# Transposing the split maxima of an attention kernel on VectorE in 32 by 32 blocks in place of a TensorE transposition and a copy

### Which function is being tuned?

```python
def attention(x, wq_w, wq_b, wk_w, wk_b, wv_w, wv_b, wo_w, wo_b):
    q = (x @ wq_w.T + wq_b).reshape(b, t, H, HD)          # H = 32, HD = 16
    k1 = (x @ wk_w.T + wk_b)                              # one head for all
    v1 = (x @ wv_w.T + wv_b)
    scores = jnp.einsum('bqhd,bkd->bhqk', q, k1) / jnp.sqrt(jnp.float32(HD))
    scores = jnp.where(causal, scores, -jnp.inf)
    weights = jax.nn.softmax(scores, axis=-1)
    attn = jnp.einsum('bhqk,bkd->bqhd', weights, v1).reshape(b, t, H * HD)
    return attn @ wo_w.T + wo_b

def ffn(x, w_gate, w_up, w_down):
    h = jax.nn.silu(oct_ternary_linear(x, w_gate)) * oct_ternary_linear(x, w_up)
    return oct_ternary_linear(h, w_down)

xn = layernorm(x)
out = x + attention(xn, ...) + ffn(xn, ...)
```

### What was edited?

The maxima are turned by one VectorE instruction that transposes each 32 by 32 block by itself, directly behind the split. The 32 columns of the split parts (2 parts x 16 query blocks) and the 4 x 32 partitions (4 heads x 32 queries) make exactly four such blocks, so a head's rows stay within its 32 partitions. The turned maxima now lie on 128 partitions with 32 elements each, where they lay on 32 partitions with 128 each, and the store to device memory is written for that. TensorE's transposition, VectorE's copy out of its bank and the three waits on `mt_read` are gone.

```diff
--- before.py
+++ after.py
@@ -51,7 +51,6 @@
 NU = len(UNITS)
 FREE = [-1, 1, 0, 2, 3]
 VISITS = [(0,), (1, 2), (3, 4)]
-TURN_BANKS = [7] + [4] * (NG - 1)
 VISIT_AT = [{2: 0, 4: 1, 7: 2}] + [{0: 0, 3: 1, 6: 2}] * (NG - 1)
 
 
@@ -60,7 +59,7 @@
 EARLY = 2
 MDT_AT = {6: (0, 3), 7: (3, 6), 8: (6, 9), 9: (9, MF)}
 ROWS_AT = {10 + 2 * (len(VISITS) * g + v): (g, v) for g in range(EARLY) for v in range(len(VISITS))}
-MAXIMA_EARLY = {17: 0}
+
 BY_ACT = ((3,), (2, 3), (2, 3))
 BUILT = [sum(DC - len(by) for by in BY_ACT[:w]) for w in range(4)]
 BUILT_ACT = [sum(len(by) for by in BY_ACT[:w]) for w in range(4)]
@@ -76,7 +75,7 @@
             DOWN_AT.setdefault((3 * j + step, s), []).append((2 * j + odd, m))
 DOWN_STEPS = 3 * NT // 2
 DOWN_ADDED = {3 * j + a: (2 * j + b - 1, n) for j in range(NT // 2) for a, b, n in ((1, 1, 2), (3, 2, 0))}
-MAXIMA_AT = 3
+
 SUMS_AT = 3
 SUMS_BANK = 6
 OUT_BANK = 7
@@ -187,7 +186,7 @@
         maskq = sb("maskq", [P, 2 * QB], BF16)
         negm = sb("negm", [P, 2, NQ])
         mparts = sb("mparts", [P, 2, 2, NQ], FP16)
-        mrows = sb("mrows", [2 * NQ, 2, P], FP16)
+        mrows = sb("mrows", [P, 2, QB], FP16)
         rden = sb("rden", [P, 2, NB])
         ps = ctx.enter_context(nc.psum_tensor("ps", [P, 8, 512], FP32))
         q_dram = nc.dram_tensor("q_parts", [2, D, TOK], FP16, kind="Internal").ap()
@@ -225,7 +224,7 @@
         mrow_st = [sem("mrow_st0"), sem("mrow_st1")]
         mrow_ld = [sem("mrow_ld0"), sem("mrow_ld1")]
         rows_ready, rows_used, m1_ready, mparts_ready = sem("rows_ready"), sem("rows_used"), sem("m1_ready"), sem("mparts_ready")
-        mt_ready, mt_read, cols_ready, exp_ready = sem("mt_ready"), sem("mt_read"), sem("cols_ready"), sem("exp_ready")
+        mrows_ready, cols_ready, exp_ready = sem("mrows_ready"), sem("cols_ready"), sem("exp_ready")
         sel_ready, pv_ready, turned_ready, rden_ready, mean_ready, attnT_ready = (
             sem("sel_ready"), sem("pv_ready"), sem("turned_ready"), sem("rden_ready"), sem("mean_ready"), sem("attnT_ready"))
         o_ready, y_ready, y_out = sem("o_ready"), sem("y_ready"), sem("y_out")
@@ -273,9 +272,8 @@
                         .rearrange("(h d) t -> d h t", d=HD)).then_inc(stack_ld[g % 2], 16)
 
             def load_maxima(g):
-                sp.wait_ge(mt_read, g + 1)
-                sp.dma_start(m_dram[g].rearrange("h r (s q) -> (r s) h q", q=QB),
-                             mrows[:, g % 2, :].rearrange("s (h q) -> s h q", h=GH)).then_inc(mrow_st[g % 2], 16)
+                sp.wait_ge(mrows_ready, g + 1)
+                sp.dma_start(m_dram[g].rearrange("h r (s q) -> (h r s) q", q=QB), mrows[:, g % 2, :]).then_inc(mrow_st[g % 2], 16)
                 sp.wait_ge(mrow_st[g % 2], 16 * (g // 2 + 1))
                 sp.dma_start(qstack[BANDS:ROWS, (g % SLOTS) * GW:(g % SLOTS + 1) * GW].rearrange("r (h x) -> r h x", h=GH),
                              m_dram[g].rearrange("h r x -> r h x")).then_inc(mrow_ld[g % 2], 16)
@@ -766,18 +764,18 @@
             def split_maxima(g):
                 dve.wait_ge(rows_used, NU * (g + 1))
                 if g >= 2:
-                    dve.wait_ge(mt_ready, g - 1)
+                    dve.wait_ge(mrows_ready, g - 1)
                 flat = negm[:, g % 2]
                 nc.vector.tensor_scalar(mparts[:, g % 2, 0, :], flat, 1.0 / MROW, None, ALU.mult).then_inc(m1_ready, 1)
                 dve.wait_ge(m1_ready, g + 1)
                 nc.vector.scalar_tensor_tensor(out=mparts[:, g % 2, 1, :], in0=flat, scalar=1.0 / MROW, in1=mparts[:, g % 2, 0, :],
                                                op0=ALU.mult, op1=ALU.subtract).then_inc(mparts_ready, 1)
 
-            def copy_maxima(g):
-                dve.wait_ge(mt_ready, g + 1)
+            def turn_maxima(g):
+                dve.wait_ge(mparts_ready, g + 1)
                 if g >= 2:
                     dve.wait_ge(mrow_st[g % 2], 16 * (g // 2))
-                nc.vector.tensor_copy(mrows[:, g % 2, :], ps[0:2 * NQ, TURN_BANKS[g], 0:P // 2].bitcast(FP16)).then_inc(mt_read, 1)
+                nc.vector.transpose(mrows[:, g % 2, :], mparts[:, g % 2].rearrange("p a s -> p (a s)")).then_inc(mrows_ready, 1)
 
             def turn_sums(g):
                 dve.wait_ge(pv_ready, g + 1)
@@ -809,8 +807,7 @@
                             maxima(g, n)
                         if v == len(VISITS) - 1:
                             split_maxima(g)
-                    if B * m + b in MAXIMA_EARLY:
-                        copy_maxima(MAXIMA_EARLY[B * m + b])
+                            turn_maxima(g)
 
             dve.wait_ge(xb_ready, NT)
             dve.wait_ge(q_ready, B * DC)
@@ -824,8 +821,6 @@
                     add_down(down_added[0])
                 if k > DOWN_STEPS:
                     add_output(k - DOWN_STEPS - 1)
-                if k + 1 < NG:
-                    copy_maxima(k + 1)
                 if rows:
                     maxima(k + EARLY, 1)
                     maxima(k + EARLY, 2)
@@ -838,6 +833,7 @@
                     maxima(k + EARLY, 4)
                 if rows:
                     split_maxima(k + EARLY)
+                    turn_maxima(k + EARLY)
                 if k and k % 2 == 0:
                     turn_means(k // 2 - 1)
             for t in range(TT, NT):
@@ -1002,8 +998,6 @@
                     pe.wait_ge(stack_ld[g % 2], 16 * COPIES * len(PAIRS) * (g // 2 + 1))
                 if NU * g + FREE[n] > 0:
                     pe.wait_ge(rows_used, NU * g + FREE[n])
-                if g == 1 and n == 2:
-                    pe.wait_ge(mt_read, 1)
                 first, blocks = UNITS[n]
                 bank = 4 * (g < EARLY) + first
                 for a, col in blocks:
@@ -1025,15 +1019,6 @@
                                                     start=False, stop=True, skip_group_check=True)
                 last.then_inc(rows_ready, 1)
 
-            def turn_maxima(g):
-                pe.wait_ge(mparts_ready, g + 1)
-                if g:
-                    pe.wait_ge(exp_ready, NBLK * (g - 1) + MAXIMA_AT)
-                else:
-                    pe.wait_ge(rows_used, NU)
-                nc.tensor.transpose(ps[0:2 * NQ, TURN_BANKS[g], 0:P // 2].bitcast(FP16),
-                                    mparts[:, g % 2].rearrange("p a s -> p (a s)"), ident16[:]).then_inc(mt_ready, 1)
-
             def scores_by_column(g, s):
                 kc, t = BLOCKS[s]
                 if g == 0 and s == 0:
@@ -1043,8 +1028,6 @@
                     pe.wait_ge(mrow_ld[g % 2], 16 * (g // 2 + 1))
                 if g or s >= 2:
                     pe.wait_ge(exp_ready, NBLK * g + s - 1)
-                if s == MAXIMA_AT + 1 and g + 1 < NG:
-                    pe.wait_ge(mt_read, g + 2)
                 at_k = (g // GB) * T + kc * P
                 qs = qstack[0:ROWS, (g % SLOTS) * GW:(g % SLOTS + 1) * GW].rearrange("r (h q) -> r h q", h=GH)
                 nc.tensor.matmul(ps[:, 4 + s % 2, :].rearrange("p (h q) -> p h q", h=GH), kstack[:, at_k:at_k + P],
@@ -1093,8 +1076,6 @@
                         g, v = ROWS_AT[B * m + b]
                         for n in VISITS[v]:
                             scores_by_row(g, n)
-                    if B * m + b in MAXIMA_EARLY:
-                        turn_maxima(MAXIMA_EARLY[B * m + b])
 
             for k in range(NG + 1):
                 for s in range(NBLK):
@@ -1103,8 +1084,6 @@
                     if k + EARLY < NG and s in VISIT_AT[k]:
                         for n in VISITS[VISIT_AT[k][s]]:
                             scores_by_row(k + EARLY, n)
-                    if k + 1 < NG and s == MAXIMA_AT:
-                        turn_maxima(k + 1)
                     if k and s == SUMS_AT:
                         weighted_sums(k - 1)
                     for tile, m in DOWN_AT.get((k, s), []):
```

### What did one profiled run look like?

How to read it: one execution, slowest core, us unless ns; L and a number is a source line. 1 busy time by engine, 2 the same in 40 slices (tenths; PEclk the granted TensorE clock), 3 DMA queues, 4 the chain that set the end, 5 groups by cost and what they waited for, 6 DMA issues and landing times.

```text
span 304.0 us, 8584 instructions
## 1 busy us (share of the span) xinstructions
PE 295.1 (97%) x3605; PEld 140.7 (46%) x3605; DVE 197.8 (65%) x397; ACT 178.5 (59%) x301; POOL 104.2 (34%) x145
## 2 busy tenths in 40 slices
PE   8998999999999999989999999999999999999994
PEld 3995444445544444434444444444444444434431
DVE  4777897544456656657688778867886878721124
ACT  1557968976433332565866577656865676566410
POOL 6220014667344444432432234232431244222210
PEclk9999999999999999979999999999999999999999
DMA  7970003456000000002112221122212220110103
GB/s 217 388 273 2 0 2 106 154 163 199 19 2 2 0 3 5 0 4 72 40 49 62 74 71 31 49 73 71 56 39 59 72 60 17 40 38 1 37 34 138
DMA packets 22295, 20.71 MB, mean 68 GB/s; under 512 B 6128, under 2 KB 19184, under 8 KB 22256
## 3 DMA queue, kind: packets, MB, share of 16 engines
q1 hardware_dynamic: 21392, 19.60, 20.5%
q10 hardware_dynamic: 864, 0.56, 0.7%
HBM read 15.69 MB, written 4.46 MB: 66 GB/s over the span
## 4 chain that ended last, share of the span: by engine, by line
PE 91%; ACT 3%; issue 3%; DVE 1%; POOL 0%; POOLq 0%; DVEq 0%
PE ps L960 25%; PE ps L989 12%; PE ps L1050 12%; PE ps L1061 11%; PE ps L1077 7%; PE ps L1022 6%; PE ps L868 5%; PE ps L878 5%; PE ps L1014 3%; PE ps L852 2%; ACT mgu L580 1%; PE ps L860 1%; ACT early L580 1%; PE ps L975 1%; PE ps L1034 1%
## 5 line engine op out<-in xcount | busy, mean ns | idle before, releaser
L762 DVE TENSOR_REDUCE negm<-ps 128x2 f32<-128x512 f32 (+7 forms) x128 | 88.9, 743 | 13.1 <-PE ps L1022 13.1
L960 PE MATMUL ps<-xhl,mgu 128*128 128x512 f16 (+1 forms) x352 | 78.2, 379 | 0.0
L580 ACT ACTIVATE mgu<-ps,escale 128x512 f32<-128x512 f32 x80 | 53.2, 687 | 28.2 <-PE ps L1050 28.1
L580 ACT ACTIVATE early<-ps,escale 128x512 f32<-128x512 f32 x80 | 53.0, 686 | 27.3 <-PE ps L1050 27.1
L1050 PE MATMUL ps<-raw,kstack 66*128 66x512 f16 x160 | 60.7, 385 | 1.7 <-ACT early L580 0.7
L960 PEld LDWEIGHTS ps<-xhl,mgu 128*128 128x128 f16 (+1 forms) x352 | 34.3, 100 | 39.4 <-issue 1.5
L989 PE MATMUL ps<-mdT,hbuf 128*128 128x512 f16 (+1 forms) x176 | 52.5, 383 | 0.0
L398 POOL TENSOR_SCALAR_AFFINE_SELECT mgu<-mgu 128x512 f32<-128x512 f32 x32 | 20.4, 637 | 56.2 <-ACT mgu L580 55.9
L398 POOL TENSOR_SCALAR_AFFINE_SELECT early<-early 128x512 f32<-128x512 f32 x32 | 20.4, 637 | 53.6 <-ACT early L580 53.5
L378 POOL TENSOR_TENSOR hbuf<-hid,hbuf 128x512 f16<-128x512 f32 (+1 forms) x22 | 25.7, 1169 | 35.2 <-ACT hbuf L535 35.2
L729 DVE SCALAR_TENSOR_TENSOR gated<-ps,sig 128x512 f32<-128x512 f32 (+1 forms) x22 | 15.2, 691 | 27.5 <-ACT sig L528 27.5
(11 more groups left out here) (113 smaller groups left out, 300.0 us busy)
## 6 DMA issues: line engine op xcount, KB each, us to landing
raw<-q_parts SPq DMA_DIRECT2D x128, 64.0 KB, 2.4
q_parts<-hbuf SPq DMA_DIRECT2D x8, 256.0 KB, 2.4
out<-x_sb SPq DMA_DIRECT2D x8, 256.0 KB, 2.1
early<-wqT SPq DMA_DIRECT2D x4, 256.0 KB, 6.8
x_sb<-x SPq DMA_DIRECT2D x2, 512.0 KB, 9.1
wo_sb<-woT SPq DMA_DIRECT2D x1, 1024.0 KB, 12.6
raw<-wg SPq DMA_DIRECT2D x1, 680.0 KB, 8.1
raw<-wu SPq DMA_DIRECT2D x1, 680.0 KB, 7.9
```

The source lines that it names most:

```text
L580: nc.scalar.activation(dst, ps[:, 4 + s % 2, :].rearrange("p (h q) -> p h q", h=GH), ACT.Exp, scale=escale[:, 0:1]).then_inc(exp_ready, 1)
L762: last = nc.vector.tensor_reduce(negm[:, g % 2, 2 * a:2 * a + 2], ps[:, bank:bank + 2, col:col + keys], axis=AX.X, op=ALU.max, negate=True)
L960: last = nc.tensor.matmul(ps[0:rows, bank, :], w[:, c, m * P:m * P + rows], xh[:, c, t], start=c == 0 and h == 0, stop=c == DC - 1 and h == 1)
```

### What were the times without the change?

| | |
|---|---|
| time, median of 3 runs | 305.67 us (304.8 to 306.53) |
| time of the profiled execution | 305.75 us |
| span of the profiled execution | 304.0 us |
| TensorE (PE) busy | 295.1 us, 97% |
| VectorE (DVE) busy | 197.8 us, 65% |
| ScalarE (ACT) busy | 178.5 us, 59% |
| GpSimd (POOL) busy | 104.2 us, 34% |
| chain that ended last, by engine | PE 91%, ACT 3%, issue 3%, DVE 1% |
| VectorE idle before its copy of the turned maxima (L780) | 15.2 us, 14 times, until TensorE's L1034 |
| granted TensorE clock, 127.9 to 137.4 us (most of step 0) | 0.82 |
| granted TensorE clock, 137.4 to 147.0 us | 1.00 |

### What happened to the run time?

Run time stayed within half a per cent, down by 0.35%.

The changed kernel took 305.06 us (median of 22 runs, 303.81 to 305.73) against 306.20 us for the kernel before, timed beside it. The ratio is 0.9965, with a 95% interval of 0.9950 to 0.9981: about 1.1 us faster. A second set of 12 runs gave 304.91 us against 306.30 us and a ratio of 0.9969 (0.9950 to 0.9988). The profiled execution of the changed kernel took 303.81 us, that of before 305.75 us.

The account below looks back on a forecast made before the run. TensorE, busy 97% of the span, was taken to set the time. Savings of 0.4 + 0.2 + 0.6 = 1.2 us led to a forecast of 304.4 us, with a range of 302.9 to 305.5 us.

Parts of the forecast that it names:

- the transposition costs TensorE almost nothing in the steps: Attention steps on TensorE: 14 removed transpositions save 0.03 us each, 0.4 us together, though the chain charges 0.16 us each.
- The transposition among the hidden-layer matmuls: TensorE, hidden-layer matmuls: removing the one transposition there was estimated to save 0.2 us.
- The stall of step 0: Step 0 on TensorE: without the 0.40 us wait for the copy, the score matmul can go 0.6 us earlier.
- The lowered clock: Step 0: the shorter stall might avoid the slow clock, bringing another 1 to 1.5 us; chance one in three.
- where VectorE has slack: VectorE, each step: its new transposition and wait take about 0.3 us, in time it has to spare.
- its way to slower: A longer VectorE tail after the split makes TensorE wait 0.1 to 0.2 us in each of 14 steps, near 307 us.
- the maxima go to memory almost a step earlier: Store of the maxima to memory: expected almost a step earlier than in the kernel before.
- The three terms of the sum: Savings on TensorE: 0.4 us in the steps, 0.2 us among the hidden-layer matmuls, 0.6 us in step 0; 1.2 us together.

### Why was the prediction right, and in which steps it was wrong?

The prediction was 304.4 us against a base of 305.67 us, 1.2 us less, and the most likely outcome was put within 0.5%. Measured were 305.06 us against 306.20 us, 1.1 us or 0.35% less. **The main cause is one stall of TensorE in step 0, the first of the 16 attention steps. TensorE waited there 0.40 us for VectorE's copy of the maxima that it had just turned, and without that wait and the transposition ahead of it the step is 0.74 us shorter at the same lowered clock. The 14 transpositions taken off the later steps gained nothing.** With only groups 0 and 1 turned by VectorE the kernel took 304.66 us against 306.26 us; with only groups 2 to 15 turned by it, 306.36 us. The clock, which falls behind the stall in many executions of either kernel, is a second and smaller part.

- **That the transposition costs TensorE almost nothing in the steps** was right. The prediction counted 0.03 us each, from a step with one against a step without. With VectorE's own delay taken out (its transposition moved behind the next reduction), steps 1 to 14 took 139.16 us against 139.73 us: 0.57 us for 14, 0.04 us each, where the chain had charged 0.16 us each. Against all four kernels whose later steps are those of before (139.61 to 140.02 us) it is 0.03 to 0.06 us each.
- **The transposition among the hidden-layer matmuls**, counted as 0.2 us, measured 0.27 us (119.03 us against 119.30 us from the projections to step 0).
- **The stall of step 0**, counted as 0.6 us, measured 0.7 us: with group 1's transposition and its copy moved ahead of the step, and the clock low as before, step 0 fell from 10.19 to 9.47 us. With the step as in the change and a low clock it was 9.45 us.
- **The lowered clock** was given one chance in three to vanish and to bring 1 to 1.5 us. Its size was right: 5 matmuls added in TensorE's idle time kept the clock up and took 1.22 us off step 0, though the stall stayed. But the prediction treated it as one event, and it is a share of executions. In the kernel before, 43 of 58 timed executions had the fall; after, 19 of 34. Taken together with the other kernels of the experiments, step 0 as before had it in 53 of 70 executions and step 0 as in the change in 33 of 57. So the change may have made the fall rarer, but counts this small only suggest it. If it did, that is worth about 0.2 us, an estimate from the shares (0.74 and 0.56) and a cost of 1.0 to 1.2 us. The two profiled executions of before and after, one with it and one without, overstate the gain (1.9 us of span).
- **The step that failed** is that VectorE's new transposition falls "where VectorE has slack", and so costs nothing. In four of the steps it has none where it matters: steps 3, 5, 9 and 11 got longer (9.63 to 9.67 us in place of 9.43 to 9.58 us), since the new 0.21 us stands ahead of a reduction that TensorE waits for. Moving it behind that reduction took 0.79 us off steps 1 to 14, and the kernel took 304.38 us against 306.30 us. The prediction named this as its way to slower, but for all 14 steps. It left it out of the sum, and with the 0.57 us that the 14 transpositions are worth it comes to a loss of 0.2 us.
- **That the maxima go to memory almost a step earlier** was wrong, without a bearing on the sum. VectorE turns them about 2.7 us earlier within a step of 9.5 us (0.53 us into step 3 and not 3.24 us), but SyncE issues eight loads of stacked queries ahead of the store, which left 3.4 us into the step and not 3.5 us.

So the total came out close in part by luck. The three terms of the sum measured 0.57 + 0.27 + 0.74 = 1.58 us where 1.2 us was counted, and the loss that was left out took 0.79 us back.

The parts of the profiled executions with a low clock add up to 0.27 + 0.74 - 0.22 = 0.79 us. Among the timed executions with the clock low the medians differ by 306.42 - 305.40 = 1.02 us. Ten of the 43 of the kernel before had a still lower mean clock (0.988 or 0.989), and without them the difference is 306.33 - 305.40 = 0.93 us. The 0.14 us that are left over are not explained.

What stays open: among the executions without the fall the medians differ by only 0.03 us (304.68 and 304.65), where the parts give 0.27 + 0.54 - 0.22 = 0.6 us (0.54 us is 8.97 - 8.43, step 0 with the clock up). With only groups 0 and 1 turned by VectorE they did differ: 304.0 us in 6 such executions against 304.66 us in 10 of the kernel before beside them, where the parts give 0.8 us. The first 9 us, ahead of the projections, differ by 1.0 us between two executions of the changed kernel, and their length may go with whether the clock falls later; no execution of the kernel before without the fall was profiled, so this is argued and not shown. Also, since steps 1 to 14 range from 139.61 to 140.02 us in the kernels whose later steps are those of before, the net loss of 0.2 us is within that spread; what is shown is that four steps got longer and why.

### What carries over to other kernels?

A small instruction on the busiest engine is worth what a step without it saves, not its share of the chain: 0.04 us here and not 0.16 us. Look for the one place where the operation's round trip makes that engine wait, and compare like places with and without it. When work moves to an engine with slack on average, put it behind the instruction that the busy engine waits for, not ahead of it: that was worth 0.79 us here. And compare several executions of each kernel by their granted clock before a difference between two traces is read as the change's.

### What did the runs show of the hardware?

- In the kernel before, idle gaps of 0.71, 0.67 and 0.40 us within 3 us were followed by a granted clock of 0.50 (1.2 GHz) for about 3 us, at a cost of 1.22 us (1.02 us in the step 0 of the change). With five matmuls of about 0.22 us each in the gaps it stayed at 1.00 in the profiled execution, and the mean clock was 0.998 or more in 12 of 12 executions, where 43 of 58 had the fall without them. The Trainium skill (TensorE: Matmul & The Clock Gate, Part 1) says that the block that sets the clock runs freely and does not restart with a kernel, so that the same kernel meets it at different points. The traces agree: step 0 with the same work ran once with a clock of 0.82 and three times with 1.00.
- The 19 warm-up matmuls at the start took 5.69 us in one execution of the changed kernel and 7.20 us in another, and the second came 1.0 us later to the projections. What made the difference isn't shown. The timeline of TensorE in the first:

```profile
1.24 5.69 PE L848 MATMUL ps<-hbuf 128*128 128x512 f16 x19 [1.24 <-DVE hbuf L670]
```

and in the second:

```profile
1.24 7.20 PE L848 MATMUL ps<-hbuf 128*128 128x512 f16 x19 [1.24 <-DVE hbuf L670]
```

- VectorE's transposition of 128 by 32 16-bit numbers took 0.211 us, no more than its copy of 32 by 128 of them out of TensorE's bank (0.212 us). It turns each block of 32 by 32 by itself, as the Trainium skill (VectorE: DVE Perf Modes, The three transpose paths) says.
